# A graph network's first layer: dense products of a group moved from behind the edge sums to ahead of them

### What is the reference?

```python
h = _layer_norm(x, g0, be0)
h = _gcn_conv(h, row, col, W0, b0) + h @ lw0.T + lb0     # layer 1: sum over edges, and a loop term
h = jax.nn.relu(h)
x_final = h
h = _layer_norm(h, g1, be1)
h = _gcn_conv(h, row, col, W1, b1) + h @ lw1.T + lb1     # layer 2 sums rows of h @ W1 over edges
h = jax.nn.relu(h)
x_final = x_final + h
return x_final @ pw.T + pb
...
def _gcn_conv(x, row, col, W, bias):
    xw = x @ W
    norm = dinv[row] * dinv[col]
    out = jax.ops.segment_sum(norm[:, None] * xw[row], col, num_segments=N)
    return out + bias
```

### What was edited?

Three lists of the first layer are reordered, one of each engine. TensorE does `dense` of window w-2 between `turn` of w-2 and `edge_sum` of w, not behind `edge_sum`. ScalarE does `copy_at` first. VectorE does `low` of w-3 ahead of `onehots` of w. The depths, buffers and waits stay as they are.

```diff
@@ scalar
                 if L == 0:
-                    peeled(ac, [(1, relu_r), (3, high), (2, copy_at), (0, radial), (1, std), (1, scaled)])
+                    peeled(ac, [(2, copy_at), (1, relu_r), (3, high), (0, radial), (1, std), (1, scaled)])
@@ vector
                 if L == 0:
-                    peeled(ve, [(1, layer_out), (0, onehots), (3, low), (1, second_norm)])
+                    peeled(ve, [(1, layer_out), (3, low), (0, onehots), (1, second_norm)])
@@ tensor
                 if L == 0:
-                    peeled(pe, [(2, turn), (0, edge_sum), (2, dense), (3, lambda w: None)])
+                    peeled(pe, [(2, turn), (2, dense), (0, edge_sum), (3, lambda w: None)])
```

### Where does the old version spend its time?

How to read it: one execution, slowest core, us unless ns; L and a number is a source line. 1 busy time by engine, 2 the same in 40 slices (tenths; PEclk the granted TensorE clock), 3 DMA queues, 4 the chain that set the end, 5 groups by cost and what they waited for, 6 DMA issues and landing times.

```text
span 5156.8 us, 103022 instructions
## 1 busy us (share of the span) xinstructions
PE 4604.1 (89%) x14896; PEld 2001.7 (39%) x14897; DVE 2862.7 (56%) x7017; ACT 2245.9 (44%) x6181; POOL 2760.6 (54%) x3416
## 2 busy tenths in 40 slices
PE   6899787788999887777888899999999999999998
PEld 5344233333444232333444333333333443444443
DVE  7555112344565112333445577777777777777776
ACT  0443232112233231112233566666666666666665
POOL 0333666777776667777767344444444444444432
PEclk9999898899999899888899899999999999999999
DMA  2232777788887777788788444444444444444443
GB/s 88 84 110 97 215 225 209 226 244 247 253 259 237 211 225 230 232 251 250 249 265 286 122 125 123 124 126 127 129 129 127 127 129 124 128 128 126 128 124 106
DMA packets 421131, 895.49 MB, mean 174 GB/s; under 512 B 61813, under 2 KB 169845, under 8 KB 420966
## 3 DMA queue, kind: packets, MB, share of 16 engines
q0 software_dynamic: 197120, 646.08, 43.5%
q1 hardware_dynamic: 169094, 220.08, 12.7%
q10 hardware_dynamic: 54880, 28.91, 1.9%
HBM read 766.42 MB, written 128.41 MB: 174 GB/s over the span
## 4 chain that ended last, share of the span: by engine, by line
PE 42%; issue 14%; DMA 14%; DVEq 11%; DVE 8%; POOL 7%; POOLq 4%; ACTq 1%; SPq 0%; ACT 0%
PE bank L1445 15%; DMA ring<-tab_d,idx 9%; POOL ring L571 6%; PE bank L1323 5%; DMA ef<-in_ef_t_dram 4%; PE bank L1435 4%; PE bank L1278 3%; PE bank L1280 3%; DVEq L1176 3%; DVE hA L1164 2%; PE bank L1302 2%; DVE dense_w L1173 2%; DVEq L1167 2%; PE bank L1364 1%; PE bank L1366 1%
## 5 line engine op out<-in xcount | busy, mean ns | idle before, releaser
L571 POOL DMA_INDIRECT ring<-tab_d,idx x1584 | 1579.2, 997 | 587.9 <-issue 397.2
L1323 PE MATMUL bank<-ring,ohp 128*128 x3904 | 1020.1, 417 | 296.4 <-POOLq L582 289.7
L531 POOL DMA_INDIRECT ring<-up_d,idx x880 | 863.4, 981 | 505.4 <-POOL idx L527 356.8
L821 ACT ACTIVATE dense_w<-hA,hC 128x128 f32<-128x128 f32 x2640 | 819.3, 388 | 544.9 <-DVE hA L1160 542.8
L1445 PE MATMUL bank<-dense_w,yb 128*128 128x512 f32 x1760 | 935.5, 613 | 57.3 <-DVE dense_w L1177 56.8
L1445 PE MATMUL bank<-dense_w,oh 128*128 128x512 f32 x1760 | 899.6, 593 | 0.0
L1323 PEld LDWEIGHTS bank<-ring,ohp 128*128 x3904 | 399.9, 104 | 884.1 <-issue 556.5
L1064 DVE TENSOR_TENSOR ohp<-iota_w,dst_f 128x512 f32 x392 | 267.4, 695 | 545.1 <-PE bank L1323 524.6
L527 POOL COPY idx<-src_i 128x2 int32 x440 | 102.6, 233 | 810.2 <-DVE dense_w L1177 772.8
L1435 PE MATMUL bank<-w,hC 64*128 64x512 f32 x1768 | 500.9, 643 | 9.3 <-DMA hC<-hid_d 9.3
L1445 PEld LDWEIGHTS bank<-dense_w,yb 128*128 128x128 f32 x1760 | 299.0, 189 | 535.6 <-issue 401.5
(11 more groups left out here) (189 smaller groups left out, 5217.9 us busy)
## 6 DMA issues: line engine op xcount, KB each, us to landing
hC<-hid_d SPq DMA_DIRECT2D x442, 64.0 KB
ring<-tab_d,idx POOLq DMA_INDIRECT x1584, 4.1
tab_d<-tout SPq DMA_DIRECT2D x98, 256.0 KB, 2.7
hlw<-hl_d SPq DMA_DIRECT2D x98, 256.0 KB, 4.6
hid_d<-hC ACTq DMA_DIRECT2D x98, 256.0 KB, 3.9
hl_d<-agg SPq DMA_DIRECT2D x74, 256.0 KB, 3.7
ring<-up_d,idx POOLq DMA_INDIRECT x880, 3.5
r_d<-r SPq DMA_DIRECT2D x49, 256.0 KB, 4.5
```

The source lines that it names most:

```text
L531: g_.indirect_dma_start(ring_v[:, b, k, :], None, table, bass.IndirectOffsetOnAxis(idx_t[:, b, k:k + 1], 0)).then_inc(S["got"][b], 16)
L571: g_.indirect_dma_start(ring_h[:, slot, k, :], None, table, bass.IndirectOffsetOnAxis(idx_b[:, slot, k:k + 1], 0)).then_inc(S["got"][slot] ...
L821: ac.mul(msg[:, b, k, 1, P + m * P:2 * P + m * P], t2[:, b, k, :], yg[:, b, 4 * k + 1 + m:4 * k + 2 + m])
L1323: ins = pe.matmul(bank[0][:, :], ohp_b[:, bass.ds(at, 1), k, :].rearrange("p b n -> p (b n)"), ring_b[:, bass.ds(slot, 1), k, h, :].rearra ...
```

### What were the times without the change?

| | |
|---|---|
| time, median of 3 runs | 5155.66 us (5146.04 to 5155.7) |
| profiled execution | 5158.72 us, span 5156.8 us |
| mean granted TensorE clock | 0.956 |
| TensorE busy, whole span | 4604.1 us (89%) |
| VectorE, ScalarE, GpSimd busy | 2862.7, 2245.9, 2760.6 us |
| `dense`, L1364 and L1366 | 392 matmul records each, 8 a window each, 592 ns median |
| `layer_out`, L1088 | 98 (two layers), 751 ns mean |
| gathers, L571 | 1584 (two layers), 997 ns mean |
| first and last matmul of L1366 | 843.1 and 1685.7 us |

### What did the forecast say?

It took gathers to bound the first layer early and TensorE behind about 1350 us. To 5156 us it added 132 of wait (45, and 92 less about 5) and 20 for the clock: 5308 us, range 5265 to 5350.

### Faster or slower?

The edit cost 4.1% of the run time.

The changed kernel takes 5366.11 us (median of 8 runs, 5355.03 to 5370.62) beside 5154.24 us for the kernel before: a ratio of 1.0414, 95% interval 1.0402 to 1.0426. It is slower by 212 us, where 5308 was forecast with 5350 as the upper end. The span of the profiled execution grew from 5156.8 to 5367.2 us, and the granted TensorE clock over the span fell from 0.956 to 0.94.

A forecast was written before the change was run, and what follows sets the result against it.

The forecast's parts named there:

- The main cause: First layer: dense(w-2) must wait until low(w-3) empties banks 2 and 3, now after the edge sums of w-1.
- The chain behind the sums: From the end of a window's edge sums, layer_out to low plus hand-overs: 5.2 us, 4.6 us longer per TensorE-bound window.
- How much of the wait counts: First layer: nothing before 1100 us, 45 us from 1100 to 1400, 92 less about 5 after; 132 us.
- the middle term: From 1100 to 1400 us, some 18 windows with slack where the added wait fits only in part: 45 us.
- the last one: From 1400 us to the layer's end, some 20 windows at 4.6 us: 92 us, less about 5 of idle time.
- The clock: With 5 us of idling per window, TensorE's granted clock drops from 1.00 towards 0.9: 20 us more.
- The rival of the forecast: First layer: gathers set the pace to the end, the ring's gathered blocks absorb the gaps; time stays 5156 us, same 0.03.

### Why the prediction had the cause right and the size wrong

**The main cause.** The change placed the dense products of window w-2 between two windows' edge sums while `low` of w-3, which empties the banks that they write, could only begin after the last of those sums. TensorE waited 214.3 us for the end of `low`, in 48 windows, where it had waited 5.3. With `high` and `low` moved to the head of their lists, and TensorE's order left as changed, the wait for `low` was 3.5 us and the kernel took 5179.46 us instead of 5366.11; with only `high` moved, the wait was 136.8 us and the time 5290.41.

**The chain behind the sums: right.** Forecast were `layer_out` 0.75, `relu_r` 0.63, `high` 0.69, `low` 2.27 and hand-overs, 5.2 us, less 0.6 for the transposes: 4.6 us of idle time a window. Measured: 4.96 us from the end of the sums to the dense products, of which 4.52 idle. ScalarE and VectorE each work through one list in order, and nothing in the diff's waits shows this chain; it comes from what stands ahead of `low` and `high` in the lists.

**How much of the wait counts: right, nearly.** The forecast said that the windows before 1100 us, bound by gathers, would hide it, that those from 1100 to 1400 us would lose 45 us and the last 20 windows 87, in all 132 us. TensorE's idle time agrees: 209.7 us of new wait less 74.2 us of idle time at the edge sums that fell away is 135.5. So does the kernel whose gap was filled with useless matmuls, which keeps the wait but not its effect on the clock: it was 134 us above the kernel before. How far each kernel is behind the kernel before, read from the start of `layer_out` in the profiled executions:

| | 12th window | 29th window | 49th, the last |
|---|---|---|---|
| kernel before, start | 1098.23 | 1395.28 | 1660.62 |
| changed kernel | 12.1 us behind | 75.3 | 210.4 |
| changed kernel, gap filled | 3.5 | 35.0 | 122.8 |
| TensorE's order changed, `high` and `low` first | 14.0 | 13.8 | 27.5 |

With the gap filled the wait cost 3.5, 31.5 and 87.7 us in the three stretches, where 0, 45 and 87 were forecast: the middle term was too high by 13 us, the last one right.

**The clock: wrong in size, and this is the step that failed.** The forecast put 20 us on a lower granted clock. It cost 73 us by TensorE's busy time (4677.4 less 4604.1) and 82 us by the run in which 18 bf16 matmuls of zeros filled the gap (5366.11 to 5283.97 us). Without that error the sum would have been 5155.66 + 132 + 73 to 82, some 5360 to 5370. The mistake was to have no sum for this term, only a level taken from earlier strips, 0.9, and a round 20 us, which is half a us for each of the 38 windows that the forecast let the wait slow. What the clock costs falls on the work behind the gap, and that work is on the path where TensorE is the bound. In the windows shown the edge sums, 24 matmuls, took 5.34 us in both kernels; the first dense product took 6.02 us where it had taken 3.60; the second took 3.60 again. Behind 1400 us the first product took 5.97 us on average (149.21 us in 25 windows) in place of 3.62 (79.62 us in 22), 2.35 us more. The table gives the same price: over the last 20 windows the changed kernel fell 47.4 us further behind than the filled one, 2.37 us a window, and 31.6 us over the 17 before them. In all 49 windows the first product grew by 106.0 us; a part of that lay where gathers hid it, and the edge sums became 39.4 us shorter in busy time (1020.1 to 980.7 us).

The Trainium skill, "TensorE: Matmul & The Clock Gate", section "HAM oscillation — how this bites in real kernels", describes this pattern: a wait that recurs between short bursts puts every burst behind it at the halved rate again, so that the cost comes once per turn of the loop and not once per kernel. The trace agrees, with 5.07 to 6.74 us for the first product of every window behind such a wait, against 3.60 to 3.67 in the kernel before behind 1400 us, and with 3.60 to 3.67 where the gap was filled.

**The rival of the forecast**, that the ring's gathered blocks would absorb the gaps, had a strip of the kernel before against it: from 1600 to 1650 us TensorE was busy 50.0 us of 50, with GpSimd at 38.02. Where TensorE was the bound there was nothing to absorb.

**What the change could have gained.** In the kernel before the place of the dense products cost TensorE next to nothing: it had waited 5.3 us at them in the whole layer, and it ran them while VectorE and ScalarE finished the window whose edges had just been summed. Even with `low` out of the way the changed order is 29 us slower (ratio 1.0055, 1.0039 to 1.0070), for the copy between the transposes and the products, which the edge sums used to cover, now lies open: 31.7 us of wait, 0.68 in a window. Only about half of the loss fits that wait: over the last 20 windows this kernel fell 13.7 us further behind, 0.68 a window, but 14.0 us were lost by the 12th window, where gathers are the bound. No run shows the cause of that half.

### What carries over to other kernels?

Before moving a consumer earlier in an in-order list, look up what its inputs and its output buffers wait for, and where those stages stand in the lists of the other engines: here three lists each in a sensible order made one chain of 5 us behind every window. Price a recurring gap on TensorE in two terms, the gap itself and the slower work behind it, and work out the second per turn from rows at both clock levels, here 2.4 us, instead of guessing it for the whole. Work that separates a producer from its consumer in the list is cover; if it is moved away, something has to take its place.

### What did the runs show of the hardware?

- TensorE's granted clock fell at gaps that came back in each window. Behind waits of 3.58 to 4.53 us eight dense matmul records took 5.07 to 6.74 us in all 48 windows; behind 2.97 us they took 5.15 to 6.73 in most windows and 3.67 in a few. Behind 1400 us, they took 3.70 behind a gap of 0.68 us and 3.67 behind the 0.63 us that the fillers left open.
- The strip's mean clock was 0.86 with the long gap and 1.00 with the gap filled. A mean of 0.86 is a mix of the two levels, 1.2 and 2.4 GHz: the weight loads of the slow product took 0.34 us and came 0.85 us apart (1718.07, 1718.92, 1719.77), those of the second product took 0.19 us and came 0.43 us apart.
- By the records the clock can fall when the gap is already over. With the wait of 2.97 us TensorE took up its work at 1626.95; the weight load at 1627.46 still took 0.19 us, those from 1628.13 on 0.33.
- Matmuls of zeros into a bank that nobody reads at that time, 18 of 512 columns in 4.05 us, kept the clock up and made the kernel 82 us faster than with the gap left empty. The Trainium skill says in "TensorE: Matmul & The Clock Gate", section "What's actually happening", that "the default state is throttled, and activity releases the throttle"; the trace agrees as far as it goes, for useless activity kept the throttle released.
